# Undivided halves of the attention probabilities, with the inverse row sums applied behind the values, in a fused attention and gated-MLP layer

## The diff under test

The shift of the exponential gains the logarithm of the scale, and the probabilities are left undivided. Each half of a round is then one instruction over all four heads (`p_hi` on ACT, `p_lo` on DVE), in place of one for each head and tile. The inverse sums, by query on the partitions, are written to DRAM in 4-byte pieces and read back as rows along the free axis, each broadcast to the 32 partitions of its head; DVE multiplies the values by them in a new step `norm`. The LO half of `aT` moves from DVE to POOL, and PE's next values wait for `norm` in place of it. Odd tiles of the V projection go to the bank of `ps_v`. The lists of all engines are laid out anew; of each only the first lines are shown.

```diff
-A_OUT = A_SCALE / (QKV_SCALE * P_SCALE)
+A_OUT = A_SCALE / QKV_SCALE
...
-SLOT = {3: 0, 2: 1, 0: 2, 1: 3}
+SLOT = {3: 0, 0: 1, 2: 2, 1: 3}
...
+BATCH_SP = """
+    load_res:-1.3 turn_p:-1.3.2.1 fetch_inverse:-1.3.2 send_inverse:0.0.0 turn_p:0.0.0.0 fetch_inverse:0.0.0
+    turn_p:0.0.0.1 store:-1.0 send_inverse:0.0.1 store:-1.1 turn_p:0.0.1.0 fetch_inverse:0.0.1 turn_p:0.0.1.1
+    store:-1.2 send_inverse:0.0.2 turn_p:0.0.2.0 store:-1.3 fetch_inverse:0.0.2 turn_p:0.0.2.1 send_inverse:0.1.0
+    fetch_inverse:0.1.0 turn_p:0.1.0.0 turn_p:0.1.0.1 send_inverse:0.1.1 fetch_inverse:0.1.1 turn_p:0.1.1.0
...
+BATCH_PE = """
+    scores:0.0.0 values:-1.3.1 project_v:0.0 values:-1.3.2 project_v:0.1 scores:0.0.1 project_v:0.2 out:-1.0
+    project_v:0.3 project_qk:0.1.0 out:-1.1 scores:0.0.2 project_qk:0.1.1 values:0.0.0 out:-1.2 out:-1.3 gate:0.0
+    up:0.0 scores:0.1.0 gate:0.1 up:0.1 values:0.0.1 gate:0.2 up:0.2 scores:0.1.1 gate:0.3 up:0.3 project_qk:0.2.0
+    gate:0.4 up:0.4 project_qk:0.2.1 gate:0.5 scores:0.1.2 up:0.5 values:0.0.2 project_qk:0.3.0 gate:0.6
...
+BATCH_DVE = """
+    down_scale:-1.3 max:0.0.0 norm:-1.3.1 norm:-1.3.2 inverse:0.0.0 v_lo:0.0 max:0.0.1 v_lo:0.1 v_lo:0.2 p_lo:0.0.0
+    add_out:-1.0 rope_cos:0.1.0 rope_swap:0.1.0 inverse:0.0.1 add_out:-1.1 max:0.0.2 v_lo:0.3 p_lo:0.0.1
+    rope_cos:0.1.1 rope_swap:0.1.1 norm:0.0.0 add_out:-1.2 inverse:0.0.2 add_out:-1.3 p_lo:0.0.2 times_gate:0.0
+    times_up:0.0 max:0.1.0 times_gate:0.1 times_up:0.1 norm:0.0.1 inverse:0.1.0 times_gate:0.2 times_up:0.2
...
+        rows = [sb(f"rows{r}", [P, len(ROUNDS[r]), P], F32) for r in range(3)]
...
-        ps_v = pb("ps_v", [P, 2, P], F32)
+        ps_v = pb("ps_v", [P, TILES, P], F32)
...
+        def v_bank(t):
+            return ps_v[:, :, :].rearrange("p t q -> p (t q)") if t % 2 else ps_a[:, :]
...
-                sp.wait_ge((p_hi, p_lo)[part], 2 * n + 2)
+                sp.wait_ge((p_hi, p_lo)[part], n + 1)
 
                 sp.wait_ge(valued, max(n - 1, 0))
                 sp.dma_start_transpose(pT[:, n % 2, part, 0:GH * WIDTH[r] // P, :],
                                        p_halves[part][:, 0:GH * WIDTH[r]]).then_inc(p_turned[part], 16)
+
+            def send_inverse(a, r):
+                n = 3 * a + r
+                sp.wait_ge(inv_done, n + 1)
+
+                if n >= 2:
+                    sp.wait_ge(inv_fetched[n % 2], 64 * (n // 2))
+                sp.dma_start(inverses_dram[n % 2, 0:len(ROUNDS[r])].rearrange("s h q -> q s h"),
+                             inverse[:, SLOTS[r], :], allow_slow_non_contiguous=True).then_inc(inv_sent, 16)
+
+            def fetch_inverse(a, r):
+                n = 3 * a + r
+                sp.wait_ge(inv_sent, 16 * (n + 1))
+
+                sp.wait_ge(aT_lo, max(n - 2, 0))
+                for h in range(GH):
+                    sp.dma_start(rows[r][h * HD:(h + 1) * HD, :, :],
+                                 inverses_dram[n % 2, 0:len(ROUNDS[r]), h, :].partition_broadcast(HD)
+                                 ).then_inc(inv_fetched[n % 2], 16)
 
...
-                    pe.wait_ge(v_lo, (b + 1) * TILES)
+                    pe.wait_ge(v_lo, b * TILES + 3)
...
+                elif t == 1:
+                    pe.wait_ge(normed, 3 * b * GROUPS)
                 else:
-                    pe.wait_ge(v_lo, b * TILES + t)
+                    pe.wait_ge(v_lo, b * TILES + t - 1)
                 for k in range(KT):
                     for xp, wp in TERMS:
-                        last = nc.tensor.matmul(ps_a[:, :], xT[:, xp, k, t * P:(t + 1) * P],
+                        last = nc.tensor.matmul(v_bank(t), xT[:, xp, k, t * P:(t + 1) * P],
...
-                pe.wait_ge(aT_lo, n)
+                pe.wait_ge(normed, n)
...
-                nc.vector.tensor_scalar(shift_p[:, SLOTS[r], :], top[:, SLOTS[r], :], -SCORE, None,
-                                        ALU.mult).then_inc(shift_done, 1)
+                nc.vector.tensor_scalar(shift_p[:, SLOTS[r], :], top[:, SLOTS[r], :], -SCORE,
+                                        float(np.log(P_SCALE)), ALU.mult, ALU.add).then_inc(shift_done, 1)
 
             def inverses(a, r):
                 n = 3 * a + r
                 dve.wait_ge(exp_done, 2 * n + 2)
-                nc.vector.tensor_scalar(inverse[:, SLOTS[r], :], sums[:, SLOTS[r], :], 1.0 / P_SCALE, None,
-                                        ALU.mult).then_inc(sums_scaled, 1)
-                dve.wait_ge(sums_scaled, n + 1)
-                nc.vector.reciprocal(inverse[:, SLOTS[r], :], inverse[:, SLOTS[r], :]).then_inc(inv_done, 1)
-
-            def split_p(a, r, pair):
-                n = 3 * a + r
-                dve.wait_ge(p_hi, 2 * n + pair + 1)
+
+                dve.wait_ge(inv_sent, max(16 * (n - 2), 0))
+                nc.vector.reciprocal(inverse[:, SLOTS[r], :], sums[:, SLOTS[r], :]).then_inc(inv_done, 1)
+
+            def split_p(a, r):
+                n = 3 * a + r
+                dve.wait_ge(p_hi, n + 1)
                 dve.wait_ge(p_turned[LO], 16 * n)
-                for h in (2 * pair, 2 * pair + 1):
-                    for i, at in ROUNDS[r]:
-                        cols = slice(at, at + (i + 1) * P)
-                        last = nc.vector.scalar_tensor_tensor(p_half(LO, r)[:, h, cols], probs[:, h, cols],
-                                                              inverse[:, SLOT[i], h:h + 1], p_half(HI, r)[:, h, cols],
-                                                              ALU.mult, ALU.subtract)
-                last.then_inc(p_lo, 1)
-
-            def split_a(a, r):
-                n = 3 * a + r
-                dve.wait_ge(aT_hi, n + 1)
-                if (a, r) == (2, 0):
-                    dve.wait_ge(w_last_lo, 1)
-                hi, lo = [aT[:, part, a % GROUPS, :].rearrange("p (t q) -> p t q", t=TILES)[:, BLOCKS[r], :] for part in (HI, LO)]
-                nc.vector.scalar_tensor_tensor(lo, ps_v[:, 0:len(ROUNDS[r]), :], A_OUT, hi, ALU.mult,
-                                               ALU.subtract).then_inc(aT_lo, 1)
+                nc.vector.tensor_tensor(p_half(LO, r), probs[:, :, 0:WIDTH[r]], p_half(HI, r), ALU.subtract).then_inc(p_lo, 1)
+
+            def norm(a, r):
+                n = 3 * a + r
+                dve.wait_ge(valued, n + 1)
+                dve.wait_ge(inv_fetched[n % 2], 64 * (n // 2 + 1))
+                nc.vector.scalar_tensor_tensor(rows[r][:, :, :], ps_v[:, 0:len(ROUNDS[r]), :], A_OUT, rows[r][:, :, :],
+                                               ALU.mult, ALU.mult).then_inc(normed, 1)
 
...
-                act.wait_ge(p_lo, max(2 * n - 1 + pair, 0))
+                act.wait_ge(p_lo, n)
...
-            def split_p(a, r, pair):
-                n = 3 * a + r
-                act.wait_ge(inv_done, n + 1)
+            def split_p(a, r):
+                n = 3 * a + r
+                act.wait_ge(exp_done, 2 * n + 2)
                 act.wait_ge(p_turned[HI], 16 * n)
-                for h in (2 * pair, 2 * pair + 1):
-                    for i, at in ROUNDS[r]:
-                        cols = slice(at, at + (i + 1) * P)
-                        last = nc.scalar.activation(p_half(HI, r)[:, h, cols], probs[:, h, cols], ACT.Copy,
-                                                    scale=inverse[:, SLOT[i], h:h + 1])
-                last.then_inc(p_hi, 1)
+                nc.scalar.activation(p_half(HI, r), probs[:, :, 0:WIDTH[r]], ACT.Copy).then_inc(p_hi, 1)
 
             def split_a(a, r):
                 n = 3 * a + r
-                act.wait_ge(valued, n + 1)
+                act.wait_ge(normed, n + 1)
                 if a % GROUPS == 0 and r == 0:
                     act.wait_ge(outed, a // GROUPS * TILES)
                 hi = aT[:, HI, a % GROUPS, :].rearrange("p (t q) -> p t q", t=TILES)[:, BLOCKS[r], :]
-                nc.scalar.activation(hi, ps_v[:, 0:len(ROUNDS[r]), :], ACT.Copy, scale=A_OUT).then_inc(aT_hi, 1)
+                nc.scalar.activation(hi, rows[r][:, :, :], ACT.Copy).then_inc(aT_hi, 1)
 
...
+            def split_a(a, r):
+                n = 3 * a + r
+                pool.wait_ge(aT_hi, n + 1)
+                if (a, r) == (2, 0):
+                    pool.wait_ge(w_last_lo, 1)
+                hi, lo = [aT[:, part, a % GROUPS, :].rearrange("p (t q) -> p t q", t=TILES)[:, BLOCKS[r], :] for part in (HI, LO)]
+                nc.gpsimd.tensor_tensor(lo, rows[r][:, :, :], hi, ALU.subtract).then_inc(aT_lo, 1)
```

More of the change, by code:

```diff
@@ new lines @@
+    turn_p:0.0.1.0 fetch_inverse:0.0.1 turn_p:0.0.1.1 send_inverse:0.0.2 turn_p:0.0.2.0 turn_p:0.0.2.1
+    fetch_inverse:0.0.2 load_x:1.2 send_inverse:0.1.0 fetch_inverse:0.1.0 turn_p:0.1.0.0 turn_p:0.1.0.1 load_row
+    send_inverse:0.1.1 fetch_inverse:0.1.1 turn_p:0.1.1.0 turn_p:0.1.1.1 send_inverse:0.1.2 turn_p:0.1.2.0
+    fetch_inverse:0.1.2 turn_p:0.1.2.1 send_inverse:0.2.0 fetch_inverse:0.2.0 turn_p:0.2.0.0 turn_p:0.2.0.1
```

(67 more changed lines are left out.)

106 lines of the change are left out of this document (51 added, 55 removed).

## What the kernel has to compute

```python
# x: (8, 512, 512) f32; 16 heads of 32; INTER = 1408
xn = layernorm(x)
q, k, v = split(xn @ Wqkv.T)                  # to heads, q and k rotated (sin, cos)
scores = q @ k.T / sqrt(32) + causal_mask
attn = softmax(scores)                        # exp(s - max) / sum
a = (attn @ v) @ WO.T
m = (silu(xn @ gate_w.T * gate_s) * (xn @ up_w.T * up_s)) @ down_w.T * down_s
return x + a + m
```

## Where the time went without the edit

| what | value |
|---|---|
| median of three runs | 1181.23 us |
| profiled execution, its own time | 1188.26 us |
| its span | 1186.5 us |
| PE busy | 1037.7 us (87%) |
| DVE busy | 933.5 us (79%) |
| ACT busy | 759.9 us (64%) |
| POOL busy | 420.4 us (35%) |
| DMA engines busy, mean of 16 | 49.7% of the span |
| granted TensorE clock, mean | 0.968 |
| chain that ended last | PE 42%, DVE 37%, issue 10%, DMA 5%, ACT 3%, POOL 2% |

### One profiled run, no edit

The page is one execution under the profiler, slowest core; times in us unless marked ns, Lnnn a source line. Parts: engine busy times, 40 slices in busy tenths (PEclk is TensorE's granted clock), DMA queues, the critical chain, the costliest instruction groups (busy, mean ns, idle before and its releaser), DMA issues.

```text
span 1186.5 us, 25619 instructions
## 1 busy us (share of the span) xinstructions
PE 1037.7 (87%) x9797; PEld 488.1 (41%) x9797; DVE 933.5 (79%) x1617; ACT 759.9 (64%) x1996; POOL 420.4 (35%) x387
## 2 busy tenths in 40 slices
...
GB/s 362 146 79 99 72 158 64 92 99 96 146 63 89 91 115 109 81 91 90 146 67 107 90 90 143 63 90 99 96 146 63 90 89 109 98 80 92 81 119 92
DMA packets 352092, 124.38 MB, mean 105 GB/s; under 512 B 336097, under 2 KB 336097, under 8 KB 351969
## 3 DMA queue, kind: packets, MB, share of 16 engines
q1 hardware_dynamic: 351968, 122.73, 49.7%
...
## 4 chain that ended last, share of the span: by engine, by line
PE 42%; DVE 37%; issue 10%; DMA 5%; ACT 3%; POOL 2%; DVEq 0%; SPq 0%; ACTq 0%; POOLq 0%
DVE p_lo_s L732 16%; DVE top L711 9%; PE ps_f L573 9%; PE ps_a L477 8%; PE ps_f L590 6%; PE ps_f L547 5%; DMA pT<-p_lo_s 4%; PE ps_a L462 4%; PE ps_s L493 3%; PE ps_f L559 3%; DVE inner L748 2%; DVE x_sin L700 2%; PE ps_s L498 2%; ACT probs L851 2%; DVE inverse L720 2%
## 5 line engine op out<-in xcount | busy, mean ns | idle before, releaser
L851 ACT ACTIVATE probs<-ps_s,shift_p 128x384 f32<-128x384 f32 (+3 forms) x512 | 263.2, 527 | 163.8 <-DVE p_lo_s L732 113.9
L732 DVE SCALAR_TENSOR_TENSOR p_lo_s<-probs,inverse,p_hi_s 128x384 f16<-128x384 f32 (+3 forms) x512 | 325.4, 693 | 14.7 <-DMA pT<-p_lo_s 9.5
L863 ACT ACTIVATE p_hi_s<-probs,inverse 128x384 f16<-128x384 f32 (+3 forms) x512 | 242.2, 549 | 26.8 <-DVE inverse L723 26.6
L711 DVE TENSOR_REDUCE top<-ps_s 128x4 f32<-128x2048 f32 (+3 forms) x128 | 187.3, 1484 | 30.3 <-PE ps_s L498 29.3
L547 PE MATMUL ps_f<-xT,w_all 128*128 128x512 f16 x704 | 172.0, 388 | 36.6 <-DVE inner L748 33.3
L935 POOL TENSOR_TENSOR x_sin<-x_sin,rope_s 128x512 f32<-128x512 f32 x64 | 86.2, 1347 | 325.2 <-DVE x_sin L700 325.2
L950 POOL TENSOR_TENSOR hT<-inner,hT 128x512 f16<-128x512 f32 x88 | 109.0, 1241 | 210.7 <-ACT hT L887 210.7
L462 PE MATMUL ps_a<-xT,w_all 128*128 128x512 f16 x768 | 178.3, 382 | 2.9 <-DVE x_sin L700 1.5
L559 PE MATMUL ps_f<-xT,w_all 128*128 128x512 f16 x704 | 173.5, 391 | 3.8 <-DVE inner L754 3.8
L573 PE MATMUL ps_f<-w_all,hT 128*128 128x512 f16 x640 | 146.8, 381 | 3.1 <-POOL hT L950 3.1
L477 PE MATMUL ps_a<-w_all,xT 128*128 128x512 f16 x384 | 103.2, 426 | 34.4 <-DVE x_sin L700 23.9
...
## 6 DMA issues: line engine op xcount, KB each, us to landing
...
hT<-x_dram SPq DMA_DIRECT2D x34, 256.0 KB, 2.8
y_dram<-hT SPq DMA_DIRECT2D x32, 256.0 KB, 2.4
x_in<-x_dram SPq DMA_DIRECT2D x30, 256.0 KB, 2.9
pT<-p_hi_s SPq DMA_TRANSPOSE x96, 4.3
pT<-p_lo_s SPq DMA_TRANSPOSE x96, 4.3
w_all<-w_dram SPq DMA_DIRECT2D x2, 256.0 KB, 4.8
...
```

What stands on the lines that cost most here:

```text
L711: last = nc.vector.tensor_reduce(top[:, SLOT[i], :], ps_s[:, :, at:at + (i + 1) * P], AX.X, ALU.max)
L732: last = nc.vector.scalar_tensor_tensor(p_half(LO, r)[:, h, cols], probs[:, h, cols], inverse[:, SLOT[i], h:h + 1], p_half(HI, r)[:, h, cols],
L851: last = nc.scalar.activation(probs[:, h, cols], ps_s[:, h, cols], ACT.Exp, bias=shift_p[:, SLOT[i], h:h + 1], scale=SCORE, accum_out=sums ...
L863: last = nc.scalar.activation(p_half(HI, r)[:, h, cols], probs[:, h, cols], ACT.Copy, scale=inverse[:, SLOT[i], h:h + 1])
```

## Timing with the edit

The kernel now needs 41.3% more time.

The kernel after took 1667.7 us, the median of four runs (1663.37 to 1673.85), against 1181.28 us: 1.413 times the time of before, 95% interval 1.408 to 1.418. It is 486 us slower.

What follows compares the result with a forecast made beforehand. The prediction took PE to bound the kernel, its products unchanged, so only idle time could be won: of 149 us, some 60 of the steady part's 104. 1181 - 60 = 1121 us, range 1080 to 1172.

Steps and rivals of the forecast that it cites:

- the price of a send: In each round behind the inverse: two dependent DMA trips at 2.4 us or a little more each, 5 to 6 us, hidden.
- The store's row: Profile row behind the DMA trips' price: a store taking 2.4 us, against which the sends' 4-byte pieces were compared.
- The counter-case: In the sends: 512 or 1024 four-byte pieces outlast a store, delaying transposes; 1 us a round, about 1217 us; slower 0.11.
- The gain: PE idle time in the steady part: some 60 of 104 us won back as DVE and ACT lose per-head overhead.
- a reserve that it didn't size: In SP's in-order queue: transposes may start later behind the sent sums, so not all idle time is counted as won.

## Review

### Why the prediction was wrong

**The main cause.** The time was lost to the way in which the inverse sums were written to memory: 512 or 1024 pieces of 4 bytes each, side by side, so that 16 fall into each 64 bytes. With the pieces put 64 bytes apart, all else of the sends as it was, the kernel took 1172.7 us instead of 1667.7. With 16 or 32 adjacent bytes in a piece it took 1167.5. The first of these read its rows from a constant table, but so did a kernel with a quarter of the pieces, side by side, and that took 1539.0. So the layout of 2 to 4 KB a round cost 495 to 500 us, and without it the kernel is about 1% faster than the one before (1180.6 to 1180.8 us beside these runs). Neither is a finished kernel: the spread pieces were never read, and from the whole pieces the rows come back in the wrong order. What a layout costs that is quick to write and comes back in order was not measured.

**How a slow send reached the end.** In two ways, and both count. The sync engine issues in list order and waited for the landings, 563.7 us in all; its transposes stood behind that wait. But with the wait removed and the sends kept, the kernel still took 1509.2 us, since a send slows whatever is behind it on the DMA engines: one transpose was 8.58 us in being issued, where the kernel before had a median of 1.8 us and a longest of 3.5, and the engines moved 45 GB/s in that time and 174 GB/s right after it. That is still 337 us more than with the pieces spread and the wait in place. Sends that nobody read, added to the kernel before, made it 1327.1 us from 1180.8. ACT and DVE could then not overwrite the halves whose transposes hadn't run: they waited 222 and 158 us for them in the changed kernel.

**The step that failed: the price of a send.** The prediction put each of the two new DMA trips at 2.4 us or a little more, from a store of 256 KB in large pieces, and let 5 to 6 us hide behind the wide halves and the transpose. For the second trip, the fetch, that was about right: it landed in medians of 3.0 and 2.1 us. For the first, the send, it was not: the fetch could go only 8.4 to 12.6 us after the send's issue. Bytes and the count of packets were the wrong measure: the 4-byte packets are recorded with a median of 9 ns, in the send that was looked at they were over 2.1 us after its issue, and then the DMA engines show nothing for 6.9 us, with no other transfer issued. The store's row was from pieces of 2 KB, and no row of the kernel before had small pieces written side by side into memory; the step needed a price that the trace could not give.

**The counter-case named the right part, at a fifth of its cost.** The prediction's strongest way to slower was that the 4-byte pieces take much longer than a store and hold up the transposes behind them. That is what happened. But it was priced at 1 us a round, 96 us in all and 1217 us, and given 0.11. The excess was some 500 us, 5.2 us a round. In the terms of the prediction's own row, a landing 6 us later than 2.4 in each of 96 rounds, with a queue that waits for it, is 576 us of blocked queue; that product was not formed. The range ended at 1172 us, below even that price of the counter-case.

**The gain was right in kind and too large.** With send and fetch taken out the kernel took 1145.0 us, 36 us below the kernel before, where 60 were expected. `p_lo` was to fall from 325 to 185 us and fell to 210 in that kernel, as an instruction over 2048 elements took 2.59 us and not the 2.3 of a reduction of that width. The reduction has one operand less and writes next to nothing; whether that makes the difference was not tried. `p_hi` was to fall to 165 us and fell to 156. DVE was to have some 760 us of work and had 801; 25 of the 41 us are those of `p_lo`. PE's idle time, from 149 us, fell to 116.5. The route with whole pieces took 22.5 us of that gain back; the prediction had counted it as free but for a reserve that it didn't size. How much of the 36 us is due to the wide halves, how much to the second bank for V and how much to the lists was not tried.

**What stands behind the slow writes.** Shown is only where they lie: 16 pieces in 64 bytes are slow, 4 pieces of 16 bytes in 64 are fast, one piece of 4 bytes in 64 is fast. That writers of the same few bytes wait for each other is argued from it, not shown; nor is it known at what distance that ends. The Trainium skill, DMA: Bandwidth & Descriptors, section Specifications, states that below 512 bytes the DMA does a read-modify-write. The runs agree only in part: by size alone the spread 4-byte pieces would be as slow, yet they landed in 2.4 and 2.9 us; pieces that read and write back the same memory would explain why the neighbours matter. The Trainium skill, DMA: Bandwidth & Descriptors, section Issuing engines are not separate DMA queues, states that transfers from any issuing engine end on the same 16 DMA engines and interleave there. By that, a send issued from another engine would spare SP the wait but not the transposes behind it the slow engines; the kernel without the wait, 1509.2 us, shows what the second part is worth, and issuing from another engine wasn't tried.

**The clock followed.** PE's busy time rose from 1037.7 to 1154.1 us for the same 9797 matmuls, with the granted clock down from 0.968 to 0.838. PE's idle time rose from 148.8 to 517.9 us, and stretches at the lower of its two levels (1.2 GHz, a granted clock of 0.50) took more of the span: by the two means, an estimated 32% of it instead of 6%. With the sends spread, PE was busy for 1033.0 us at a mean clock of 0.952. So this part is a result of the stalls, not a cause of its own; how much of the 486 us came by way of it was not measured.
